# Cross-attention with layer norm: another order of the work ahead of batch 0

### Which function is being tuned?

```python
B, S, D, H, DH = 16, 512, 512, 16, 64          # x and ctx: [16, 512, 512] f32
Q = (x @ Wq + bq);  K = (ctx @ Wk + bk);  V = (ctx @ Wv + bv)      # [B, S, 1024], 16 heads of 64
scores = einsum('bhqd,bhkd->bhqk', Q, K) / sqrt(64) * mask
attn = softmax(scores, axis=-1)
ctx = einsum('bhqk,bhkd->bhqd', attn, V)
y = x + (ctx @ Wo + bo)
out = (y - mean(y)) * rsqrt(var(y) + 1e-5) * gamma + beta
```

### Which lines change?

Each engine gets an opening of its own. The weights of Q, K and V are rounded and split by column halves (four tiles each), and the scores of pair 0 stand ahead of the preparation of V's weights. VectorE takes the context's maxima between W_q's bound sum and its reading, and splits the first context in place of GpSimd. Wo is staged in acc's buffer (lower half) and in the upper half of ctx16, and is prepared inside batch 0: maxima near the start, scale behind pair 3, rounding and splitting around pairs 4 and 5. bias_output runs behind fill K5. The values of pair 2 wait for the bias to be added, where those of pair 0 did.

```diff
@@ -68,8 +68,7 @@
         ctx_at = aligned_base()
         ctx16 = sb("ctx16", [P, PAIRS, 2, S], F16)
         staged = {"q": stage("wq_staged", [P, DT, WIDTH], probs_at), "k": stage("wk_staged", [P, DT, WIDTH], p16_at),
-                  "v": stage("wv_staged", [P, DT, WIDTH], pT_at + DT * WIDTH * 4),
-                  "o": stage("wo_staged", [P, PAIRS, D], ctx_at)}
+                  "v": stage("wv_staged", [P, DT, WIDTH], pT_at + DT * WIDTH * 4)}
         raw = sb("raw", [P, 2, DT, S])
         w16 = {w: sb(f"w{w}16", [P, DT, 2, WIDTH], F16) for w in "qkv"}
         w16["o"] = sb("wo16", [P, PAIRS, 2, D], F16)
@@ -77,7 +76,10 @@
         qk16 = {t: sb(f"{t}16", [P, 2, 2, S], F16) for t in "qk"}
         v16 = sb("v16", [P, 2, KT, 2, GW], F16)
         mask_sb = sb("mask_sb", [P, QT, S])
+        acc_at = aligned_base()
         acc = sb("acc", [P, QT, D])
+        wo_low = stage("wo_low", [P, PAIRS // 2, D], acc_at)
+        wo_high = stage("wo_high", [P, PAIRS // 2, D], ctx_at + PAIRS // 2 * 2 * S * 2)
         bo_b, gamma_b, beta_b = sb("bo_b", [P, D]), sb("gamma_b", [P, D]), sb("beta_b", [P, D])
         bias_col = {n: sb(f"b{n}_col", [P, PAIRS]) for n in "qkv"}
...
+        def wo_tiles(js):
+            half = PAIRS // 2
+            return wo_low[:, js, :] if js.start < half else wo_high[:, js.start - half:js.stop - half, :]
+
+        def weight_rows(w, js):
+            return wo_tiles(js) if w == "o" else staged[w][:, js, :]
+
         def weight_tile(w, j):
             if w == "o":
-                return staged["o"][:, j, :], w16["o"][:, j, 0, :], w16["o"][:, j, 1, :]
+                return wo_tiles(slice(j, j + 1))[:, 0, :], w16["o"][:, j, 0, :], w16["o"][:, j, 1, :]
             cut = slice(j // DT * GW, (j // DT + 1) * GW)
             return staged[w][:, j % DT, cut], w16[w][:, j % DT, 0, cut], w16[w][:, j % DT, 1, cut]
 
-        def batches(eng, body):
-            body(None, None, 0, False)
+        def batches(opening, body):
+            opening()
             body(None, 0, 1, True)
             for b in range(1, B - 1):
...
                 if is_first(n) and not early:
@@ -253,7 +262,10 @@
 
             def load_acc(n, tiles):
                 for q in tiles:
-                    if not is_first(n):
+                    if is_first(n):
+                        sp.wait_ge(w_split["o"], PAIRS)
+                        sp.wait_ge(bias_out_ready, 1)
+                    else:
                         sp.wait_ge(stored[q], n * DMA)
                     sp.dma_start(acc[:, q, :], x[n, q * P:(q + 1) * P, :]).then_inc(acc_in[q], DMA)
 
...
+                if w == "o":
+                    pe.wait_ge(ctx_split, 1)
                 n = PAIRS if w == "o" else DT
                 nc.tensor.matmul(ctx_ps[:, W_COL[w]:W_COL[w] + n], ones[:, :].to_broadcast([P, P]), w_max[w], start=True, stop=True).then_inc(
                     w_summed[w], 1)
@@ -371,10 +386,11 @@
 
             def bias_output():
                 pe.wait_ge(vo_back_ready, 1)
-                pe.wait_ge(scale_ready, 3)
+                pe.wait_ge(ctx_split, 2)
                 pe.wait_ge(bias_in, 3 * DMA)
                 for j in range(PAIRS):
-                    mm = nc.tensor.matmul(ctx_ps[:, :], bias_col["v"][:, j:j + 1].to_broadcast([P, P]), staged["o"][:, j, :],
+                    mm = nc.tensor.matmul(ctx_ps[:, :], bias_col["v"][:, j:j + 1].to_broadcast([P, P]),
+                                          wo_tiles(slice(j, j + 1))[:, 0, :],
                                           start=j == 0, stop=j == PAIRS - 1)
                 mm.then_inc(bias_out_ready, 1)
 
...
-                fresh = is_first(n) and k == 0
-                if fresh and kind in "VO":
-                    pe.wait_ge(w_split[kind.lower()], PAIRS)
-                elif is_first(n) and kind in "QK" and k in (0, GROUP):
+                if is_first(n) and kind == "O" and k == 0:
+                    pe.wait_ge(w_split["o"], PAIRS)
+                elif is_first(n) and kind in "QKV" and k in (0, GROUP):
                     pe.wait_ge(w_split[kind.lower()], DT * (1 + k // GROUP))
                 parts = PAIRS if kind == "O" else DT
                 for j in range(parts):
@@ -450,9 +465,13 @@
                 for q in range(QT):
                     pe.wait_ge(pT_in[par][q], turn_no(n, p))
                 if is_first(n) and p == 0:
-                    pe.wait_ge(bo_ready, 1)
+                    pe.wait_ge(bound_ready, 3)
                 else:
                     pe.wait_ge(ctx_split, n * PAIRS + p)
+                if is_first(n) and p == 1:
+                    pe.wait_ge(w_scale_step["o"], 1)
+                if is_first(n) and p == 2:
+                    pe.wait_ge(bo_ready, 1)
                 if p == 3:
                     pe.wait_ge(bound_ready, bound_no(min(n + 1, LAST) if isinstance(n, int) else n + 1))
                 for t in range(KT):
@@ -466,13 +485,29 @@
                                                   stop=t == KT - 1 and plane == 1)
                 mm.then_inc(pv_ready, 1)
 
+            def opening():
+                sum_weight_rows("q")
+                sum_first_bound(0)
+                sum_weight_rows("k")
+                sum_first_bound(1)
+                fill(0, "Q", 0)
+                fill(0, "Q", 1)
+                fill(0, "K", 0)
+                scores(0, 0, range(0, 2))
+                fill(0, "K", 1)
+                fill(0, "Q", 2)
+                scores(0, 0, range(2, 4))
+                scores(0, 1, range(0, 2))
+                sum_weight_rows("v")
+                sum_first_bound(2)
+                fill(0, "K", 2)
+                fill(0, "V", 0)
+                scores(0, 1, range(2, 4))
+                fill(0, "V", 1)
+                fill(0, "V", 2)
+                scores(0, 2, range(0, 2))
+
             def body(prev, here, nxt, first):
-                opening = prev is None and here is None
-                if opening:
-                    sum_weight_rows("q")
-                    sum_first_bound(0)
-                    sum_weight_rows("k")
-                    sum_first_bound(1)
                 if here is not None and not first:
                     users.update((FILL_BANK[f"{kind}{k}"], fill_read(here - 1 + ahead, kind, k))
                                  for kind, k, ahead in (("V", 2, 1), ("K", 2, 1), ("O", 0, 0)))
@@ -498,9 +533,15 @@
                     fill(prev, "O", 3)
                 if here is not None:
                     fill(here, "Q", 5)
+                if first:
+                    sum_weight_rows("o")
+                if here is not None:
                     values(here, 1)
                     scores(here, 4, range(2, 4))
                     fill(here, "K", 5)
+                if first:
+                    bias_output()
+                if here is not None:
                     fill(here, "V", 5)
                     fill(here, "V", 6)
                     scores(here, 5, range(0, 2))
...
@@ -631,11 +666,12 @@
 
             def round_context(n, p):
                 act.wait_ge(pv_ready, pair_no(n, p))
-                if p == 0:
-                    if is_first(n):
+                if is_first(n):
+                    if p == PAIRS // 2:
                         act.wait_ge(w_split["o"], PAIRS)
-                    else:
-                        act.wait_ge(out_ready, out_no(n - 1, QT - 1))
+                        act.wait_ge(bias_out_ready, 1)
+                elif p == 0:
+                    act.wait_ge(out_ready, out_no(n - 1, QT - 1))
                 nc.scalar.activation(ctx16[:, p, 0, :], ctx_ps[:, :], ACT.Copy, scale=P_DOWN).then_inc(ctx_rounded, 1)
 
             def standardize(n, tiles):
@@ -645,16 +681,37 @@
                     nc.scalar.activation(acc[:, q, :], acc[:, q, :], ACT.Identity, scale=rstd[:, q:q + 1],
                                          bias=shift[:, q:q + 1]).then_inc(centered, 1)
 
+            def opening():
+                for n, vec in (("q", bq), ("k", bk), ("v", bv)):
+                    with nc.allow_non_contiguous_dma(reason="once, 1024 values to columns"):
+                        act.dma_start(bias_col[n][:, :], vec.rearrange("(j p) -> p j", p=P)).then_inc(bias_in, DMA)
+                round_weight("q", range(0, DT))
+                round_input(0, "x", range(DT), early=True)
+                round_weight("q", range(DT, PAIRS))
+                round_weight("k", range(0, DT))
+                round_input(0, "c", range(DT), early=True)
+                round_weight("k", range(DT, PAIRS))
+                evacuate(0, "Q", 0)
+                evacuate(0, "Q", 1)
+                evacuate(0, "K", 0)
+                exponentials(0, 0, range(0, 4))
+                evacuate(0, "K", 1)
+                exponentials(0, 0, range(4, 8))
+                round_probs(0, 0, range(0, 4))
+                evacuate(0, "Q", 2)
+                round_weight("v", range(0, DT))
+                round_probs(0, 0, range(4, 8))
```

(173 more changed lines are left out.)

### What does the profiler show before the change?

The page is one execution under the profiler, slowest core; times in us unless marked ns, Lnnn a source line. Parts: engine busy times, 40 slices in busy tenths (PEclk is TensorE's granted clock), DMA queues, the critical chain, the costliest instruction groups (busy, mean ns, idle before and its releaser), DMA issues.

```text
span 2202.4 us, 37555 instructions
## 1 busy us (share of the span) xinstructions
PE 2099.0 (95%) x12348; PEld 883.9 (40%) x12348; DVE 1947.7 (88%) x4283; ACT 1787.5 (81%) x3809; POOL 1030.6 (47%) x1576
## 2 busy tenths in 40 slices
PE   2689999999999999999999999999999999999985
PEld 1234444444444444444444444444444444444432
DVE  6779899999989999998999999899999989999882
ACT  3669798797978879797887969889797988979791
POOL 2116264362735437273553737355372635537244
PEclk9799999999999999999999999999999999999997
DMA  6368879797897978799797979979797897979683
GB/s 224 72 120 167 179 139 212 134 192 155 176 201 128 215 136 187 158 168 206 131 208 142 184 160 175 201 136 198 147 186 158 168 211 132 196 144 184 136 162 87
DMA packets 1117603, 364.00 MB, mean 165 GB/s; under 512 B 1073504, under 2 KB 1073504, under 8 KB 1117408
## 3 DMA queue, kind: packets, MB, share of 16 engines
q1 hardware_dynamic: 1114288, 361.58, 82.0%
q10 hardware_dynamic: 3120, 0.01, 0.1%
HBM read 76.30 MB, written 16.78 MB: 42 GB/s over the span
## 4 chain that ended last, share of the span: by engine, by line
PE 91%; DVE 4%; DMA 2%; POOL 1%; ACT 1%; issue 1%; POOLq 0%; ACTq 0%; DVEq 0%; SPq 0%
PE fill_ps L390 21%; PE fill_ps L391 19%; PE fill_ps L392 19%; PE score_ps L443 16%; PE ctx_ps L464 15%; DVE score_ps L917 1%; DMA pT<-p 1%; DVE p L931 1%; DMA bv_col<-in_L_xattn_bv 1%; DVE small L799 1%; PE ctx_ps L377 0%; ACT probs L615 0%; DVE wk L836 0%; DVE wq L836 0%; POOL acc L1261 0%
## 5 line engine op out<-in xcount | busy, mean ns | idle before, releaser
L615 ACT ACTIVATE probs<-score_ps,neg_max 128x512 f32<-128x512 f32 x1024 | 692.2, 687 | 154.4 <-POOL neg_max L1216 146.0
L917 DVE CUSTOM_DVE_ANT_0 score_ps<-score_ps,mask_sb,small 128x512 f32<-128x512 f32 x1024 | 724.0, 754 | 100.1 <-PE score_ps L443 97.1
L629 ACT ACTIVATE p<-probs,inv_sum 128x512 f16<-128x512 f32 x1024 | 674.3, 720 | 100.6 <-DVE inv_sum L925 89.6
L931 DVE SCALAR_TENSOR_TENSOR p<-probs,inv_sum,p 128x512 f16<-128x512 f32 x896 | 697.9, 816 | 12.0 <-ACT p L629 10.2
L1216 POOL TENSOR_SCALAR neg_max<-row_max 128x2 f32<-128x2 f32 x512 | 155.3, 303 | 689.8 <-DVE row_max L917 689.7
L443 PE MATMUL score_ps<-k,q 64*128 64x512 f16 x3072 | 388.4, 379 | 11.3 <-ACT probs L615 5.7
L464 PE MATMUL ctx_ps<-pT,v 128*64 128x512 f16 x3072 | 359.8, 384 | 18.5 <-DMA pT<-p 14.5
L464 PEld LDWEIGHTS ctx_ps<-pT,v 128*64 128x64 f16 x3072 | 165.6, 110 | 205.2 <-issue 76.5
L1222 POOL TENSOR_SCALAR down_sum<-row_sum 128x4 f32<-128x4 f32 x256 | 76.2, 298 | 357.2 <-ACT probs L615 349.2
L443 PEld LDWEIGHTS score_ps<-k,q 64*128 64x128 f16 x3072 | 127.5, 94 | 251.5 <-issue 99.3
L615 ACT ACTIVATION_READ_ACCUMULATOR probs<-score_ps,neg_max 128x1 f32 x1024 | 210.4, 205 | 0.0
(11 more groups left out here) (91 smaller groups left out, 2960.4 us busy)
## 6 DMA issues: line engine op xcount, KB each, us to landing
raw<-in_xt SPq DMA_DIRECT2D x64, 256.0 KB, 3.4
raw<-in_ct SPq DMA_DIRECT2D x64, 256.0 KB, 3.5
mask_sb<-in_mask_Bx1xSxS_fk SPq DMA_DIRECT2D x64, 256.0 KB, 3.6
acc<-in_x SPq DMA_DIRECT2D x64, 256.0 KB, 3.7
out<-acc SPq DMA_DIRECT2D x64, 256.0 KB, 2.8
pT<-p SPq DMA_TRANSPOSE x512, 4.6
wq_staged<-in_L_xattn_Wq SPq DMA_DIRECT2D x4, 512.0 KB, 7.3
wk_staged<-in_L_xattn_Wk SPq DMA_DIRECT2D x4, 512.0 KB, 11.2
```

The lines of the kernel that those rows point to most:

```text
L615: nc.scalar.activation(probs[:, i % E_TILES, :], score_ps[:, i % 4, :], ACT.Exp, bias=neg_max[:, p % 2, i:i + 1], accum_out=row_sum[:, p % ...
L629: nc.scalar.activation(p16[:, q, a, 0, :], probs[:, i % E_TILES, :], ACT.Copy, scale=inv_sum[:, p % 2, i:i + 1]).then_inc(p_rounded, 1)
L917: nc.vector.tensor_tensor_reduce(out=score_ps[:, i % 4, :], in0=score_ps[:, i % 4, :], in1=mask_sb[:, q, :], scale=score_scale, scalar=-3. ...
L931: nc.vector.scalar_tensor_tensor(out=p16[:, q, a, 1, :], in0=probs[:, i % E_TILES, :], scalar=inv_sum[:, p % 2, i:i + 1], in1=p16[:, q, a, ...
```

### How long did it take before?

| | |
|---|---|
| time, median of 3 runs | 2202.15 us (2201.57 to 2203.34) |
| profiled execution: time / span | 2204.18 us / 2202.4 us |
| busy share of the span: TensorE / VectorE / ScalarE / GpSimd | 95% / 88% / 81% / 47% |
| TensorE busy from 0 to 32 us | 1.95 us |
| VectorE busy from 0 to 32 us | 23.19 us |
| bound of W_q read by VectorE, bound of W_k read | 22.04 us, 36.94 us |
| GpSimd, one tile of an input: start to next start | 1.9 us (38.15 to 40.05) |
| first masking on VectorE, first maxima of Wo | 70.13 us, 98.77 us |
| first fill of batch 0's own stretch (K3) | 114.29 us |

### What was expected?

The prediction took one chain through VectorE and short round trips, not TensorE, to bound the kernel up to 160 us. It summed 28 - 7 - 4 - 2 = 15 us gained, so 2187 us, range 2177 to 2196.

### Did it help?

Run time stayed within half a per cent, down by 0.46%.

The changed kernel takes 2191.78 us (median of 5 runs, 2191.03 to 2193.49) against 2202.15 us (2201.57 to 2203.34): ratio 0.9954, 95% interval 0.9939 to 0.9968. It is 10.4 us faster. The profiled execution took 2193.11 us, its span 2191.3 us.

A forecast was written before the change was run, and what follows sets the result against it.

The forecast's parts named there:

- What bounds the start: Up to 160 us: one chain through VectorE and short round trips bounds the kernel, not TensorE.
- The gain of the opening: Before batch 0: first scores at 39 us, 30 earlier; batch 0 begins near 86 us, 28 earlier.
- the term of 28: Start of batch 0 (fill K3, 114.29 us before): begins near 86 us, a gain of 28 us.
- bias_output, the product of b_v and Wo, on TensorE: Inside batch 0: bias_output becomes TensorE time there, about 7 us given back.
- The wait for the added bias: Batch 0, values of pair 2: wait for four masked tiles, V5's evacuation and the bias, about 4 us idle.
- VectorE's load through Wo: Batch 0: Wo's maxima and split, 10 us, land on a VectorE 83% to 92% busy; 2 us new idle.
- The mis-sized term: Inside batch 0: given back are bias_output 7 us, the wait for the bias 4 and VectorE's load 2.
- The way to the other side: Batch 0: Wo's work makes engines wait in turn, giving back all 28 us and more, 2208 us; slower: chance 0.02.

### Why was the prediction right in direction and range, and too high in size?

Forecast were 2187 us in a range of 2177 to 2196, and faster by over 0.2% with a chance of 0.93. Measured were 2191.78 against 2202.15: 10.4 us gained where 15 were forecast.

**The main cause.** The new order of each engine's opening brings the gain: with it alone, and Wo prepared behind the opening as before, the kernel took 2190.94 us against 2203.14, 12.2 us faster. With the old opening and only Wo's preparation moved into batch 0 it took 2205.85 us. In the full change VectorE is 30.0 us earlier at the evacuation of K3, the first fill of batch 0 (87.77 against 117.81 us), and TensorE is 10.8 us earlier from the values of pair 3 to the end of batch 0's pairs; the 19.2 us between are Wo's preparation inside batch 0, with the waits and the slow clock that it brings.

**What bounds the start.** The forecast said that up to 160 us VectorE's order and short round trips bound the kernel, not TensorE. Right: reordering alone, with the same number of matmuls (12348 in both), moved everything behind it.

**The gain of the opening.** Forecast: first scores at 39 us and batch 0 begun 28 us earlier. Measured: 41.41 us, and 30.0 us on VectorE. The scores came 2.4 us later than forecast, and VectorE stood at K3 at 87.77 us, close to the forecast start of batch 0 at 86; but the same point of VectorE before is 117.81 us, not the 114.29 us where TensorE's fill began. TensorE itself began the fill of K3 at 81.16 us, 33 earlier, because that fill no longer waits behind Wo and runs under VectorE's masking. The lead that went on into batch 0 was 30.0 us, so the term of 28 was 2 us too low, and this hid part of the error below.

**bias_output, the product of b_v and Wo, on TensorE.** Forecast 7 us inside batch 0; measured 6.9 at full clock and 0.76 us to start. Right.

**The wait for the added bias.** The values of pair 2 wait until VectorE has done four maskings, evacuated V5 and added the bias. Forecast 4 us; measured 3.57. Adding the bias ahead of those maskings removed it, and the kernel took 2188.80 us.

**VectorE's load through Wo.** Forecast 2 us of idle; measured 2.7, at one point: the values of pair 1 waited until VectorE had taken Wo's scale, three splits late. Wo's maxima, 4.5 us, cost nothing, since they fell into a gap of VectorE.

**The mis-sized term** is what is given back inside batch 0: bias_output, the wait for the bias and VectorE's load, 7 + 4 + 2 = 13 us, measured 19.2. What it left out is that a wait of TensorE can cost twice. The step charged each wait with its idle time only; but around both the granted clock fell to 0.50, and the values of pairs 1 and 2 behind them took 5.33 us instead of 2.78, 5.1 us together. For pair 2 the wait is shown to be the cause: with the bias added early it went, and the same values took 2.78 us. For pair 1 the cause is in part open: with Wo's scale also taken early, the wait right ahead of its values fell from 2.29 to 0.35 us, and they still took 4.47. Of the other 1.1 us, 1.0 are small excesses of the terms (0.7 of bias_output, 0.7 of Wo's scale, less 0.4 of the bias wait). 30.0 less 19.2 is 10.8 us, the lead seen in the trace; the times say 10.4.

**The way to the other side**, Wo's inserted work making batch 0 give back all 28 us and more, did not happen in the full change, but it was the right place to look: in the kernel with the old opening and only Wo moved, 18.2 us of lead at K3 turned into a lag of 1.7 us at the values of pair 3.

**What stays open.** Whether the full change is slower than its opening alone is not settled by times: 10.4 and 12.2 us, with intervals that overlap (0.9939 to 0.9968 and 0.9933 to 0.9958). The traces say 10.8 and 11.7. Nor is it shown which part of the new opening carries the gain: the weights by column halves, V's preparation behind the first scores, the context's maxima in the wait for W_q's bound, and the context split on VectorE were never run apart.

### What carries over to other kernels?

Where an engine's order sets a start-up, put the shortest chain to the steady work first and price it alone. Work moved from a start-up into a stretch where the limiting engine is full is not hidden: ask what it adds there, which buffer it borrows (here one PSUM bank, in which values, Wo's sum and the bias take turns), and what its readers stand behind in their own order. A wait of TensorE may have to be priced with the matmuls behind it at half clock as well (2.6 us each time for 24 matmuls here, with waits of 2.3 and 3.6 us right ahead of them), but a wait that is taken away is partly met again at the next hand-off of the same slow engine (2.41 us here).

### What did the runs show of the hardware?

- The length of TensorE's gap alone does not tell whether the granted clock falls. Behind single gaps of 2.09 us (kernel before), 2.45 (the new opening with Wo behind it as before) and 2.41 (the change with the bias added earlier) it stayed at 1.00 in the windows around them; during one of 3.57 us it fell. In the changed kernel it also fell behind a gap of 2.54 us at 104.79 us (0.66 from 105 to 110 us), where VectorE set the pace and the lead of 30 us was kept, and in the kernel before behind one of 2.02 us at 135.04 us (0.53 from 137 to 139 us). And with 2.71 and 0.35 us around the sum of 0.36 us it fell about 1 us after the matmuls had begun again: the fall can come when the wait is over. The rows of the two gaps of 2.54 and 2.02 us, each with the window behind it:

```profile
104.79 0.39 PE L458 MATMUL score_ps<-k,q 64*128 64x512 f16 x1 [2.54 <-ACT probs L650]
...
105.00:110.00 5.00, 4.72 (x19) 1.43 (x19) 5.00 (x11) 5.00 (x12) 0.38 (x2) 0.66 0.95 205
```

```profile
135.04 0.39 PE L443 MATMUL score_ps<-k,q 64*128 64x512 f16 x1 [2.02 <-ACT probs L615]
...
137.00:139.00 2.00, 1.94 (x7) 0.55 (x8) 2.00 (x6) 2.00 (x5) 0.19 (x1) 0.53 1.20 206
```

- b_v, 4 KB, took 13.8 us from issue to landing in the kernel after and 14.2 before, and lies on the chain that ended last ahead of W_q's bound. b_q and b_k, of the same size and issued just ahead of it, took 3.5 and 5.1 us in the kernel after. In both kernels W_q's bound waits for all three, though it reads b_q alone; what a wait for b_q alone would give was not tried.
